# Dealing the fp32 products of a compressed interaction network out over the tiles

## The diff under test

All fp32 products of TensorE are dealt out over the slots of the tiles: layer 1 as 1, 2, 2 and 2 pair tiles in four tiles that begin with the last of the group before; layer 3 in eight pieces of at most five products, in tiles 1 to 8; the perceptron in tiles 9 to 13. VectorE's pair products go one a tile, before the seventh of its eight steps; GpSimd's go 1, 1 and 2 in three tiles, its spreading of x0 one tile at a time, two tiles ahead, and its gathers 2, 3, 2 and 3 a tile. The Gram buffer grows from 128 to 192 columns, as layer 3 of a chunk is read while the next chunk's products arrive. The transposes of x0 go to the spare columns of the Gram bank, and the Gram product comes last in the slot. The two small inputs of row numbers become one.

```diff
-VPAIRS = 3
-PPAIRS = NK - VPAIRS
+VPAIRS = [0, 1, 3]
+PPAIRS = [2, 4, 5, 6]
+GR = CH + CH // 2
...
-L1_IN = {1: range(0, VPAIRS), 2: range(VPAIRS, NK)}
+SIDE_BEFORE = 6
+LAYER1_IN = {1: (1, [0, 1]), 2: (1, [2, 3, 4, 5, 6])}
+VPAIRS_IN, PPAIRS_IN = {0: (1, VPAIRS)}, {0: (1, PPAIRS)}
+for group in range(2, NGROUPS):
+    T0 = GT * (group - 1)
+    LAYER1_IN.update({T0 - 1: (group, [0]), T0: (group, [1, 2]), T0 + 1: (group, [3, 4]), T0 + 2: (group, [5, 6])})
+    VPAIRS_IN.update({T0 - 2: (group, [0]), T0 - 1: (group, [1]), T0: (group, [3])})
+for group in range(2, NGROUPS):
+    T0 = GT * (group - 1)
+    for at, k in [(T0 - 2, [2]), (T0 - 1, [4]), (T0, [5, 6])]:
...
-L1_OUT = 2
-VPAIRS_IN, PPAIRS_IN, DIAG_IN = 0, 0, 2
-GATHERS_IN = {1: range(0, 6), 2: range(6, 7), 3: range(7, FPL)}
+GATHERS_IN = {0: range(0, 2), 1: range(2, 5), 2: range(5, 7), 3: range(7, FPL)}
-L3_IN, MLP1_IN, MLP2_IN, MLP3_IN = 1, 2, 3, 4
+L3_IN = {1 + n: range(5 * n, min(5 * n + 5, F0)) for n in range(8)}
+L3_LAST = max(L3_IN)
+MLP1_IN, MLP1_DENSE_IN, MLP1_REST_IN, MLP2_IN, MLP3_IN = 9, 10, 11, 12, 13
...
-        gram = sb("gram", [M, FP, CH])
+        gram = sb("gram", [M, FP, GR])
...
             def chunk(c, last):      # GpSimd
                 for tt in range(TPC - 1 if last else TPC):
                     fold(c, tt)
-                    if i == PPAIRS_IN and more:
-                        multiply_pairs(c, g + 1)
-                    if i == DIAG_IN and more:
-                        spread_x0(c, g + 1)
+                    if T + 2 < NCH * TPC:
+                        spread_x0((T + 2) // GT, (T + 2) % GT)
+                    at = PPAIRS_IN.get(T, ())
+                    for group, ks in zip(at[::2], at[1::2]):
+                        multiply_pairs(group, ks)
...
             def slot(c, tt, last):   # TensorE
...
+                if c * TPC + tt in LAYER1_IN:
+                    layer1(*LAYER1_IN[c * TPC + tt])
+                if not zero(c):
+                    if tt in L3_IN:
+                        layer3(c - 1, L3_IN[tt])
...
+                if i == X0P_IN and not (last and g == NG - 1):
+                    x0_positions(c * NG + g + 1)
                 if i > 0:
                     gram_product(c, g, i - 1)
...
                 for n, (kind, used) in enumerate(STEPS):     # VectorE
+                    if n == SIDE_BEFORE and c * TPC + tt in VPAIRS_IN:
+                        multiply_pairs(*VPAIRS_IN[c * TPC + tt])
```

More of the change, by code:

```diff
@@ L48 @@
 NSTEPS = len(STEPS)
-L1_IN = {1: range(0, VPAIRS), 2: range(VPAIRS, NK)}
+SIDE_BEFORE = 6
[8 more added lines that the diff above has]
+    for at, k in [(T0 - 2, [2]), (T0 - 1, [4]), (T0, [5, 6])]:
+        assert at not in PPAIRS_IN or at == 0
+        PPAIRS_IN[at] = PPAIRS_IN.get(at, ()) + (group, k)
+LAST_L1 = {T: group for T, (group, ks) in LAYER1_IN.items() if ks[-1] == NK - 1}
 X0P_IN = 1
-L1_OUT = 2
-VPAIRS_IN, PPAIRS_IN, DIAG_IN = 0, 0, 2
-GATHERS_IN = {1: range(0, 6), 2: range(6, 7), 3: range(7, FPL)}
-L3_IN, MLP1_IN, MLP2_IN, MLP3_IN = 1, 2, 3, 4
+GATHERS_IN = {0: range(0, 2), 1: range(2, 5), 2: range(5, 7), 3: range(7, FPL)}
+L3_IN = {1 + n: range(5 * n, min(5 * n + 5, F0)) for n in range(8)}
+L3_LAST = max(L3_IN)
+MLP1_IN, MLP1_DENSE_IN, MLP1_REST_IN, MLP2_IN, MLP3_IN = 9, 10, 11, 12, 13
 W2_PIECES = 3
@@ L71, in step_before @@
     return earlier[-1] + 1 if earlier else 0
[L76 to L79, removed]
 def l3_use(c):
-    return c * 8 + 6 if not (isinstance(c, int) and c == NCH - 1) else 8 * NCH - 4
+    return c * 4
 def mlp1_use(c):
-    return c * 8 + 7
+    return c * 4 + 1
 def mlp2_use(c):
-    return c * 8 + 8 if not (isinstance(c, int) and c == NCH - 1) else 8 * NCH - 3
+    return c * 4 + 2 - (c == NCH - 1)
 def mlp3_use(c):
-    return c * 8 + 9 if not (isinstance(c, int) and c == NCH - 1) else 8 * NCH - 2
+    return c * 4 + 3 - (c == NCH - 1)
 def build(nc, t):
@@ L183, in by_parity, with multiplied, gram_rows @@
             return c * (NG // 2 * each) + (g // 2 + 1) * each
-        def multiplied(c, g, k):
-            if zero(c) and g == 0:
+        def multiplied(group, k):
+            if group == 0:
                 return vpairs_ready, k + 1
-            if k < VPAIRS:
-                return vpairs_ready, c * (NG * VPAIRS) + (NK + (g - 1) * VPAIRS + k + 1)
-            return ppairs_ready, c * (NG * PPAIRS) + ((g - 1) * PPAIRS + k - VPAIRS + 1)
+            if k in VPAIRS:
+                return vpairs_ready, NK + (group - 1) * len(VPAIRS) + VPAIRS.index(k) + 1
+            return ppairs_ready, (group - 1) * len(PPAIRS) + PPAIRS.index(k) + 1
+        def gram_rows(c):
+            first = c * CH % GR
+            return [(first, CH)] if first + CH <= GR else [(0, CH // 2), (first, CH // 2)]
         @block.sync
@@ L276, in gather, with multiply_pairs, spread_x0 @@
                         ).then_inc(rows_in[p], 16)
[L278 to L281, removed]
+            def multiply_pairs(group, ks):
+                p = group % 2
+                pool.wait_ge(factor_in[p], by_parity(0, group, 16 * SPT))
+                for k in ks:
                     n = PAIR_ROWS[k]
-                    pool.wait_ge(shifted_in[p][k], by_parity(c, g, 16))
+                    pool.wait_ge(shifted_in[p][k], by_parity(0, group, 16))
                     nc.gpsimd.tensor_tensor(pairs[0:n, p, k, :], pairs[0:n, p, k, :], factor[0:n, p, :],
                                             ALU.mult).then_inc(ppairs_ready, 1)
[L287 to L297, removed]
+            def spread_x0(group, i):
+                p = group % 2
+                if group >= 2:
+                    pool.wait_ge(gram_ready, (group - 2) * GT + i + 1)
+                pool.wait_ge(x0pos_ready, group + 1)
+                nc.gpsimd.tensor_tensor(
+                    x0diag[:, p, i, :, :], x0pos[:, p, i, :].unsqueeze(1).broadcast_to([128, TB, FP]),
+                    rowmask[:].unsqueeze(2).broadcast_to([128, TB, FP]), ALU.mult).then_inc(diag_ready, 1)
             def fold(c, tt):
@@ L336, in _ @@
             spread_x0(0, 0)
+            spread_x0(0, 1)
             gather(0, 2, range(FPL))
@@ L341, in chunk @@
                     g, i = tt // GT, tt % GT
-                    more = not (last and g + 1 >= NG)
-                    ahead = not (last and g + 3 >= NG)
+                    T = c * TPC + tt
                     fold(c, tt)
-                    if i == PPAIRS_IN and more:
-                        multiply_pairs(c, g + 1)
-                    if i == DIAG_IN and more:
-                        spread_x0(c, g + 1)
-                    if i in GATHERS_IN and ahead:
-                        if 0 in GATHERS_IN[i]:
+                    if T + 2 < NCH * TPC:
[3 more added lines that the diff above has]
+                        multiply_pairs(group, ks)
+                    if not (last and g + 3 >= NG):
+                        if i == 0:
                             number_rows(c, g + 3)
@@ L361, in take_aux, with x0_positions, layer1 @@
                     pe.wait_ge(aux_drained, use)
[L363 to L368, removed]
+            def x0_positions(group):
+                p = group % 2
+                pe.wait_ge(x0_in[p], by_parity(0, group, 16 * LANES))
+                if group > 0:
+                    pe.wait_ge(gram_drained, GT * (group - 1) + X0P_IN - 1)
                 for i in range(GT):
+                    at = TB * FP + i * F0
                     last = nc.tensor.transpose(
-                        aux[:, i * FP:i * FP + F0],
+                        gbank[:, at:at + F0],
                         x0per[0:F0, p, i * TB:(i + 1) * TB, :].rearrange("p b d -> p (b d)"), ident[0:F0, 0:F0])
[L373 to L378, removed]
+                return last
+            def layer1(group, ks):
+                p = group % 2
+                if ks[0] == 0 and group > 0:
+                    pe.wait_ge(l1_drained, group)
                 for k in ks:
                     n = PAIR_ROWS[k]
-                    pe.wait_ge(*multiplied(c, g, k))
+                    pe.wait_ge(*multiplied(group, k))
                     last = nc.tensor.matmul(l1bank[:], w1[0:n, k, :], pairs[0:n, p, k, :],
@@ L423, in slot @@
                 g, i = tt // GT, tt % GT
[L424 to L428, removed]
+                if c * TPC + tt in LAYER1_IN:
[3 more added lines that the diff above has]
+                        layer3(c - 1, L3_IN[tt])
+                    if tt == MLP1_IN:
+                        take_aux(mlp1_use(c - 1))
+                        mlp1_sum1(c - 1, aux)
+                    if tt == MLP1_DENSE_IN:
+                        mlp1_dense(c - 1, aux)
+                    if tt == MLP1_REST_IN:
+                        mlp1_rest(c - 1, aux).then_inc(aux_full, 1)
+                    if tt == MLP2_IN:
+                        mlp2(c - 1)
+                    if tt == MLP3_IN:
+                        mlp3(c - 1)
+                if i == X0P_IN and not (last and g == NG - 1):
```

(93 more changed lines are left out.)

41 lines of the change are left out of this document (17 added, 24 removed).

## The computation

```python
e = stack([tbl_f[ids[:, f]] for f in range(39)], axis=1)      # b=512, f=39, d=16
x0 = xk = e
for W in (f0, f1, f2):                  # (39*39, 128), (128*39, 128), (128*39, 128)
    z = einsum('bfd,bgd->bfgd', x0, xk).reshape(b, f * g, d)
    xk = einsum('bpd,pm->bmd', z, W)
    outs.append(xk)
z = sum(concatenate(outs, axis=1), axis=-1)                   # b, 384
h = relu(concatenate([z, dense_ctx], axis=1) @ W_top1 + b_top1)
h = relu(h @ W_top2 + b_top2)
y = h @ W_top3
```

## The kernel as it stood

| what | us |
|---|---|
| median of three runs | 721.11 |
| the profiled execution, its own time | 723.65 |
| its span in the profile | 721.8 |
| TensorE matmul busy (2866 instructions) | 655.2 (91%) |
| TensorE weight load busy | 491.7 (68%) |
| VectorE busy | 527.3 (73%) |
| GpSimd busy | 512.7 (71%) |
| ScalarE busy | 486.1 (67%) |
| TensorE line 382, layer 1 (112 pair tiles in 224 instructions), busy | 107.0 |
| one Gram product (line 395) in the chain of waits | 0.54 |
| one addition of VectorE (line 711), shortest and longest from 246 to 285 us | 0.68 and 1.65 |
| one group's transfers, first issue at 265.22 us to the end of the last issue | 16.4 |

### One profiled run, no edit

One profiled execution on the slowest core, in us unless ns is written; L12 is line 12 of the kernel. 1 busy time (PEld: TensorE's weight loads), 2 busy tenths in 40 slices (PEclk: granted clock), 3 DMA queues, 4 the chain that ended last, 5 costly groups with the idle time before them and its releaser, 6 DMA issues.

```text
span 721.8 us, 10763 instructions
## 1 busy us (share of the span) xinstructions
PE 655.2 (91%) x2866; PEld 491.7 (68%) x2866; DVE 527.3 (73%) x1309; ACT 486.1 (67%) x1672; POOL 512.7 (71%) x499
## 2 busy tenths in 40 slices
PE   0389999899989989999899998999899998999997
PEld 0146766576768776767677886766577876777877
DVE  1258887979793586979886388887969359797980
ACT  2127877678773676968685485877768367787971
POOL 5867898878892686888788476898868568365420
PEclk9989999999999999999999999999999999999999
DMA  7248422130303003031311303113130301200000
GB/s 195 48 107 255 102 63 92 22 93 11 103 11 99 4 12 101 3 79 35 81 32 21 93 2 84 29 21 92 22 92 7 104 4 22 89 1 0 2 1 1
DMA packets 52653, 40.28 MB, mean 56 GB/s; under 512 B 26808, under 2 KB 36870, under 8 KB 52593
## 3 DMA queue, kind: packets, MB, share of 16 engines
q1 hardware_dynamic: 42433, 35.76, 17.5%
q0 software_dynamic: 5120, 1.29, 1.6%
q10 hardware_dynamic: 5040, 2.56, 1.4%
HBM read 9.95 MB, written 1.31 MB: 16 GB/s over the span
## 4 chain that ended last, share of the span: by engine, by line
PE 64%; POOL 12%; DVE 12%; issue 5%; ACT 4%; DMA 2%; SPq 1%; DVEq 0%; POOLq 0%; ACTq 0%
PE ybank L415 13%; PE ybank L417 13%; PE ybank L416 13%; PE l1bank L382 12%; DVE scaled L705 6%; POOL rows L273 5%; PE aux L447 5%; PE gbank L395 4%; DVE pairs L668 4%; ACT prod L570 3%; POOL both L305 2%; DVE added L711 2%; POOL x0diag L294 2%; POOL both L307 2%; POOL x L312 1%
## 5 line engine op out<-in xcount | busy, mean ns | idle before, releaser
L570 ACT ACTIVATE prod<-ybank,x0pos 128x128 f32<-128x128 f32 x1536 | 419.9, 386 | 76.6 <-PE ybank L417 36.1
L705 DVE SCALAR_TENSOR_TENSOR scaled<-ybank,x0pos,scaled 128x128 f32<-128x128 f32 x704 | 198.7, 341 | 122.7 <-PE ybank L417 121.2
L415 PE MATMUL ybank<-w2h,x1h 128*128 128x512 f32 (+1 forms) x640 | 263.5, 412 | 24.6 <-DVE scaled L705 23.0
L417 PE MATMUL ybank<-w2h,x1l 128*128 128x512 f32 (+1 forms) x640 | 250.0, 391 | 0.0
L416 PE MATMUL ybank<-w2l,x1h 128*128 128x512 f32 (+1 forms) x640 | 249.4, 390 | 0.0
L273 POOL DMA_INDIRECT rows<-in_table,row_ids x160 | 182.2, 1139 | 44.1 <-issue 37.5
L305 POOL TENSOR_TENSOR both<-scaled,added 128x512 f32<-128x512 f32 x63 | 86.0, 1365 | 124.5 <-DVE added L711 124.2
L711 DVE TENSOR_TENSOR added<-prod,added 128x512 f32<-128x512 f32 x192 | 160.4, 836 | 6.9 <-ACT prod L570 4.5
L415 PEld LDWEIGHTS ybank<-w2h,x1h 128*128 128x128 f32 x640 | 121.4, 190 | 59.5 <-DVE scaled L705 31.7
L416 PEld LDWEIGHTS ybank<-w2l,x1h 128*128 128x128 f32 x640 | 121.4, 190 | 24.4
L417 PEld LDWEIGHTS ybank<-w2h,x1l 128*128 128x128 f32 x640 | 121.7, 190 | 24.0
(11 more groups left out here) (58 smaller groups left out, 282.6 us busy)
## 6 DMA issues: line engine op xcount, KB each, us to landing
pairs<-x0per SPq DMA_DIRECT2D x80, 234.0 KB
factor<-x0per SPq DMA_DIRECT2D x48, 78.0 KB
rows<-in_table,row_ids POOLq DMA_INDIRECT x160
gram<-in_f ACTq DMA_DIRECT2D x3, 832.0 KB, 11.2
x0per<-x0per SPq DMA_DIRECT2D x32, 78.0 KB
pairs<-x0per SPq DMA_DIRECT2D x16, 156.0 KB
bounce<-rows SPq DMA_DIRECT2D x16, 80.0 KB, 1.6
x0per<-bounce SPq DMA_DIRECT2D x48, 20.0 KB
```

The lines of the kernel that those rows point to most:

```text
L415: nc.tensor.matmul(out, x1h[:, p, pos], high, start=True, stop=False)
L417: nc.tensor.matmul(out, x1l[:, p, pos], high, start=False, stop=True).then_inc(y_ready, 1)
L570: done = nc.scalar.activation(prod[:, n % PRODS, j * M:(j + 1) * M], ybank[q % RING][:, j * M:(j + 1) * M], ACT.Copy, scale=x0pos[:, p, i, ...
L705: last = nc.vector.scalar_tensor_tensor(out=scaled[:, slot, cols], in0=ybank[q % RING][:, cols], scalar=x0pos[:, p, i, f:f + 1], in1=start ...
```

## Measured

Run time went down by 4.7%.

The changed kernel takes 687.52 us, the median of four runs (686.45 to 688.05), against 721.49 us for the kernel before in the same comparison: a ratio of 0.9525, 95% interval 0.9507 to 0.9543, 34 us faster. The forecast was 696 us, with a range from 687: the time lies half a microsecond inside its lower end.

A forecast was written before the change was run, and what follows sets the result against it. TensorE was taken to bound the kernel, busy 655.2 of 721.8 us, losing time to unevenness. About 19 us of waits and about 6 of slow pace should go: 721 - 25 = 696 us, range 687 to 710.

The forecast's parts named there:

- light tiles: Two TensorE tiles in four, without layer 1: 7.3 us against VectorE's 8.2, so TensorE stops 15 times for 23.0 us.
- the 8.2 us: VectorE's total work per tile, which the prediction compared with TensorE's tiles of 7.3 us before and 9.0 us after.
- the head: The kernel's start, until 48 us; predicted to stay as it is.
- tiles of 10.1 us among tiles of 9.0: TensorE's tiles after the change: 9.0 us with about two pair tiles each, 10.1 with a piece of layer 3.
- 29.4 us of waits: TensorE's waits, 23.0 us of stops plus 6.4 on GpSimd's fold; about 19 should go.
- the slow pace: Matmuls 0.80 us apart instead of 0.23 behind a long stop; about 10 us if half the stops have it, 6 go.
- the tail: The part behind the last tile; predicted to stay as it is.
- I expect no wait: Pair products up to two tiles earlier still find their transfers done, with 16.4 us of transfer issues behind the last gather.
- The other side: GpSimd falls behind, slowing VectorE's additions; 0.7 us waits in 48 of 64 tiles, 34 us, about 730 us; slower 0.07.

## Looking back

### Why the time fell, and where the prediction held

The changed kernel takes 687.5 us where 696 was forecast (range 687 to 710). The direction was right; the gain is 34 us and not 25, and the time lies within the range by half a microsecond only. The reason given for most of the gain was wrong, so that the forecast came near is in part luck: what the prediction did not name is worth 19 us, and what it built on is worth less than it said.

**The main cause, which the prediction did not name.** The prediction laid TensorE's stops to its two light tiles of 7.3 us in every four, shorter than the 8.2 us that VectorE's total comes to per tile, and the gain to dealing layer 1 and the side work out. What made the stops is the place of VectorE's three pair products (the input of layer 1, made once a group): behind the last step of a tile, where they hold up the next tile's first step while the banks and product buffers fill, and where they take 3.8 us beside GpSimd's fold. All 15 stops stand in the tile behind such a block, one for each. Moving them before the seventh step, in the kernel before and with nothing else changed, took 703.5 us against 722.5 beside it (ratio 0.9739, 0.9713 to 0.9766): 19 us of the 34. The other way round, with everything else already back in blocks, the same move was worth 20.2 us (721.2 to 701.0), and TensorE's waits on VectorE went from 24.0 us in 15 stops to 8.6 in 8. The light tiles are still there after the move, and none of the five stops on VectorE that are left, 4.9 us in all, is in one of them. What some of them have is a wait of up to 0.9 us for GpSimd's fold, as before the move: 8 such waits (6.4 us) became 11 (8.9 us), and in the changed kernel there is none. Which part of the change removed these was not tested by itself. The wrong step is the comparison with an average: the 8.2 us include the side work itself and the head. Where VectorE has no side work it can follow at 7.2 us, as four tiles in a row near the end of the kernel before show, 7.23 to 7.27 us each without a stop (GpSimd has no gathers and products there either). The list of waits names only who ended a stop; the products stand in VectorE's timeline just before it.

How much of the 19 us is the position among the steps and how much the overlap with the fold was not separated. One run bears on it: with GpSimd's side work alone put back in blocks, VectorE's products, one a tile and before the seventh step, were drawn out as well, to 1251 and 1166 ns from 679 and 685, and chunks 1 and 2 grew by only 1.3 and 0.4 us. There the drawn-out products cost little, but each tile of TensorE had more room.

**Layer 3's pieces.** The prediction saw in them tiles of 10.1 us among tiles of 9.0, and that came: in chunks 1 and 2 of the changed kernel tiles with a piece take 9.2 to 10.6 us, tiles with neither a piece nor a part of the perceptron 8.1 to 9.0. With layer 1 and the side work in blocks, layer 3 and the perceptron in blocks as well took 701.0 us, and dealt out 689.5: 11.5 us for the two. With layer 1 dealt out layer 3's pieces are worth nothing: 688.2 us with layer 3 in a block, 687.5 in pieces. So a worth measured for one part depends on the others. That either gives the light tiles more TensorE time, and one is enough, fits these times but is argued and not shown.

**Layer 1 and the side work dealt out**, from which the prediction had most of its gain, are worth 2 us together once the products are moved and layer 3 is in pieces: with all three back in blocks (layer 1, VectorE's and GpSimd's side work) the kernel took 689.5 us. Each alone put back cost more, 8 us (layer 1), 13 (VectorE's products, with waits for transfers in it) and 10 (GpSimd's), so the parts fit each other and don't add up. GpSimd's blocks help when layer 1 and VectorE are in blocks (699.6 to 689.5 us) and hurt when they are not. Of these 10 us 4.5 lie in chunk 0: with GpSimd's products still early it waited 5.6 us for group 2's transfers, and TensorE stood 4.6 us for it. The rest is not settled.

Undone one after the other, then, the parts are 2.0 us (layer 1 and the side work dealt out), 11.5 (layer 3 and the perceptron) and 20.2 (the place of the products), and 1.3 are left to the kernel before: 35 us in all. The difference between 703.5 us, the kernel before with the move alone, and 701.0, the changed kernel with everything but the move in blocks, is 2.5 us for the head, the order in the slot and the transposes.

**The sum.** Of 29.4 us of waits about 19 should go: 20.1 went (29.4 to 9.3). That the size came out is a coincidence: of the 9.3 us left 6.8 are a new wait for transfers, which the prediction had ruled out, so that all but 2.5 us of the old waits went. Of the slow pace about 6 of 10 us should go: the kernel before has 17.0 us of matmuls at half clock between its first tile and its last, the changed kernel 7.8, so as an estimate from these (half of each) the slow pace cost 8.5 us and costs 3.9, a gain of 4.6. It followed 5 of the 15 stops, not half of them. From the first tile to the last the kernel is 29.9 us shorter, about 5 us more than these two terms; what makes these 5 us was not separated.

**The head.** That the head stays as it is was wrong. In the profiled executions the first tile starts at 42.3 us instead of 48.4: with one load of row numbers instead of two the first gather starts at 3.80 us and not at 6.79, and TensorE's first wait, for the transfers behind the gathers, ends at 23.1 us instead of 27.9. Part of the 6 us is spread between executions: the kernel before with only the products moved, whose head is the old one, started its first tile at 44.4 us, and the nine traces with the new head (the changed kernel and eight variants of it) start it at 40.7 to 42.6. In the kernel with all side work, layer 3 and the place put back, the early head gave only 1.3 us in the end (721.2 against 722.5); from its first tile to its last it took 5.6 us longer in the trace, and which of the remaining changes (the order in the slot, the transposes) does that stays open. That the tail stays as it is held: 30.4 us in both.

**The transfers.** "I expect no wait" was wrong for one group. VectorE waits 10.1 us and TensorE 6.8 us for group 2, whose transfers stand behind the perceptron's weights in the queue; with the products of that group two tiles later, as with all side work in blocks, chunk 0 took 151.9 us instead of 156.5. From there on the estimate held: VectorE waited for no transfer from 100 to 640 us.

**The other side.** GpSimd as the new bound, with 730 us, did not come: in the changed kernel no matmul waited on GpSimd. VectorE's additions did get slower, from 836 to 898 ns on average, without a stop from it.

### What to carry to other kernels

Side work on an engine that empties a ring of buffers can cost more by where it stands among the steps than by its total: here it belonged where most buffers are free, and away from the moment at which the last step starts an engine that it collides with. Before work is spread over tiles, move the block by itself; here one moved call gave 19 of 34 us. Undoing parts one at a time from the finished kernel did not find this, as the place was not among them and the others stand in for each other; undoing them all, one after the other, did.

### What the runs showed of the hardware

With the products moved, an issue of a gather on GpSimd that began 0.16 us after the first of VectorE's three products took 2.54 us, and the two around it 0.96 and 1.04. Over the whole trace of that kernel the 19 issues that ran beside VectorE's pair products took 1.77 us on average, and the 72 that ran beside no product and no addition of VectorE 0.98.

One stop of TensorE of 2.35 us was followed by the lower clock (0.56 granted over the next 3.84 us), another of the same length was not (1.00 over the next 3.39 us); nor was one of 0.89 us (matmuls 0.23 us apart behind it).
